# Norms and results moved to GpSimd, the last output and the first product split, and a new order of all steps

### Which function is being tuned?

```python
for l in range(2):
    m_left, m_right = h @ W_left[l].T, h @ W_right[l].T
    u_left, u_right = h @ m_left.T / 384**0.5, h @ m_right.T / 384**0.5
    u = u_left * (adj_tri + diag_mask) + u_right * adj_tri.T
    e = exp(u) * adj
    attention = e / (e.sum(axis=2, keepdims=True) + 1e-10)
    ctx = attention @ (h @ W_lin[l].T + b_lin[l])
    h = relu((ctx - mean(ctx)) / (std(ctx, ddof=1) + 1e-3) * ln_a[l] + ln_b[l])
x = layernorm(x + h)                      # "the first norm", step x1
a = q @ k.T * 384**-0.5 + adj             # 12 heads of 32
a = softmax(a), rows that are all zero give zero
x = layernorm(x + (a @ v) @ Wo.T + bo)    # "the result"
```

### Which lines change?

- The norm `x1` of each graph, and `result` of graphs 0 to 6, go from VectorE to GpSimd, with the same operation.
- Graph 7's output product, addition, statistics, result and store are done in two halves of 192 columns; its results stay on VectorE.
- The first product of all (graph 0, layer 0, first third) takes each of its two graphs by itself for its first side.
- The small eps term is computed on ScalarE, from PSUM, and has a semaphore of its own.
- The timetable is a new one, so the order of the steps changes on every engine, and with it the PSUM banks.

```diff
-                dve.bn_stats(bn[FIRST][s][:, :], bank(n, f"ctx{l}", 0, H)).then_inc(own.sem, 1)
-                dve.tensor_scalar(eps_term[s][:, :], bank(n, f"ctx{l}", H, H + 1), 1e-3, W_SCALE * 1e-3 * 1e-10,
-                                  ALU.mult, ALU.add).then_inc(dve_took.sem, 1)
+                dve.bn_stats(bn[FIRST][s][:, :], bank(n, f"ctx{l}", 0, H)).then_inc(dve_took.sem, 1)
+            def eps(n, l):
...
+                act.wait_ge(dve_took.sem, dve_took.at(n, f"ctx{l}"))
+                act.activation(eps_term[s][:, :], bank(n, f"ctx{l}", H, H + 1), ACT.Identity, bias=least_eps[:, :],
+                               scale=1e-3).then_inc(eps_ready.sem, 1)
-                dve.wait_ge(root_ready.sem, root_ready.at(n, name))
-                return dve.tensor_scalar(x1_of(n), source, moments[k][s][:, 0:1], ln_scale[k][s][:, :],
-                                         ALU.subtract, ALU.mult)
+                pool.wait_ge(root_ready.sem, root_ready.at(n, name))
+                return pool.tensor_scalar(x1_of(n), source, moments[k][s][:, 0:1], ln_scale[k][s][:, :],
+                                          ALU.subtract, ALU.mult)
+            def first_norm(n):
+                normed(n, FIRST, "sum", z[n % SETS][:, :]).then_inc(x1_ready.sem, 1)
+            def last_norm(n):
+                normed(n, LAST, "out", x1_of(n)).then_inc(result_ready.sem, 1)
+            def first_m(n):
...
+                for g in sorted(both(n), key=lambda g: x_hi_ready.at(g, "x_hi")):
+                    act_split(0, g)
+                    split_product(to[:, 1, g, :], lambda h, t: w[h][:, 0, t, :], halves_of(actT, g))
+                weight_split(n, SIDES[0][0][1])
+                split_product(to[:, 0], lambda h, t: w[h][:, 1, t, :],
+                              lambda h, t: actT[h][pair_set(n)][:, t]).then_inc(filled.sem, 1)
+            def y_half(n, k):
...
+                split_product(bank(n, f"y{k}", 0, columns), lambda h, t: oT[h][n % SETS][:, t, :],
+                              lambda h, t: w_full[h][:, O, t * H + k * columns:t * H + (k + 1) * columns])\
+                    .then_inc(filled.sem, 1)
+            def store_half(n, k):
+
+                sp.wait_ge(result_ready.sem, result_ready.at(n, f"result{k}"))
+                sp.dma_start(out[n][:, half(k)], x1_of(n)[:, half(k)]).then_inc(half_stored, 16)
-        result_ready = Signal(sem("result_ready"), simple("result"))
+        result_ready = Signal(sem("result_ready"), simple("result", *(f"result{k}" for k in range(HALVES))))
```

More of the change, by code:

```diff
@@ L45 @@
[L45 to L59, removed]
@@ L95 @@
-6:live 7:probs1 6:prob_scale 3:o_lo 6:v_bias 6:p_scale0 5:v 6:p_scale1 7:min 3:y 0:result 6:p_scale2 6:pT0 7:probs2
-3:add 7:inverse 6:pT1 7:live 5:pT0 7:prob_scale 5:v_bias 6:p_copy0 6:pT2 6:p_copy1 3:bn_out 6:p_copy2 0:store 4:add
-3:aggr_out 7:p_scale0 2:bn_out 5:pT1 1:result 2:aggr_out 5:p_copy0 2:var_out 5:pT2 6:oT 7:pT0 7:p_scale1 5:p_copy1
-3:var_out 4:bn_out 7:p_scale2 5:p_copy2 6:o_hi 4:aggr_out 3:root_out 6:o_lo 1:store 7:pT1 7:p_copy0 2:root_out 5:oT
-7:pT2 5:o_hi 4:var_out 6:y 7:v_bias 5:o_lo 3:result 2:result 7:p_copy1 7:p_copy2 7:oT 5:y 6:add 4:root_out 4:result
@@ L100 @@
-4:store 7:o_hi 6:bn_out 7:o_lo 6:aggr_out 2:store 6:var_out 5:add 7:y 5:bn_out 3:store 6:root_out 6:result 6:store
-5:aggr_out 7:add 5:var_out 7:bn_out 7:aggr_out 7:var_out 5:root_out 7:root_out 5:result 5:store 7:result 7:store
+0:load_xT 1:load_xT 0:x_hi 0:first_x_lo 0:load_w0 0:load_w1 0:w_hi0 0:w_hi1 1:x_hi 0:load_w2 2:load_xT 3:load_xT 0:w_lo0
+0:w_hi2 1:first_x_lo 0:w_lo1 2:x_hi 2:x_lo 0:load_w3 0:w_lo2 3:x_hi 0:load_w4 3:x_lo 0:m0_0 1:load_adj 0:m_hi0_0 1:masks
+0:m0_1 2:m0_0 0:w_hi3 0:m_hi0_1 0:w_hi4 0:load_adj 0:w_lo3 0:m_lo0_0 0:w_lo4 0:m0_2 0:masks 0:m_lo0_1 2:m0_1 0:load_w5
@@ new lines @@
+2:lin_bias0 3:exp0 0:zT 3:att0 0:load_w7 1:relu 1:h_hi 3:lin0 3:lin_bias0 2:ctx0 0:relu 0:h_hi 2:bn_ctx0 2:eps0 1:h_lo
+2:aggr_ctx0 3:ctx0 3:bn_ctx0 0:w_hi6 0:w_lo6 1:lin1 3:aggr_ctx0 0:w_hi7 0:h_lo 2:root_ctx0 3:root_ctx0 4:load_xT
+1:lin_bias1 2:spread0 3:eps0 3:spread0 0:m1_0 2:scale0 3:scale0 5:load_xT 2:shift_ctx0 3:shift_ctx0 0:w_lo7 0:m1_1
+3:norm0 3:zT 0:m1_2 0:m_hi1_0 0:m_lo1_0 2:norm0 2:zT 0:m_hi1_1 0:lin1 3:relu 0:m_hi1_2 0:load_w11 0:m_lo1_1 0:m_lo1_2
+1:u1 3:h_hi 0:lin_bias1 2:relu 1:mask1 2:h_hi 0:u1 0:mask1 3:h_lo 2:h_lo 0:side1 5:x_hi 1:load_x 0:load_w10 0:load_w13
@@ new lines @@
+1:side1 3:lin1 0:exp1 1:exp1 4:x_hi 3:load_x 0:edge_bias 0:att1 0:w_hi13 2:m1_0 1:att1 0:ctx1 2:m_hi1_0 0:bn_ctx1 1:ctx1
+4:x_lo 2:m1_1 2:m1_2 5:x_lo 7:load_xT 2:lin1 0:load_w12 2:m_lo1_0 1:bn_ctx1 0:w_hi11 0:aggr_ctx1 1:aggr_ctx1 0:eps1
+0:root_ctx1 1:eps1 1:root_ctx1 2:m_hi1_1 0:spread1 1:spread1 2:m_lo1_1 4:load_adj 2:m_hi1_2 0:scale1 0:shift_ctx1
+1:scale1 0:norm1 0:w_hi12 2:m_lo1_2 1:shift_ctx1 0:w_hi9 6:load_xT 2:u1 3:edge_bias 1:norm1 0:gain 2:mask1 0:sum
+5:load_adj 3:u1 1:gain 0:bn_sum 2:side1 6:x_hi 7:x_hi 2:edge_bias 4:m0_0 0:aggr_sum 0:w_lo12 4:m0_1 0:var_sum 2:exp1
@@ new lines @@
+3:mask1 4:masks 4:m_hi0_0 4:m0_2 4:m_hi0_1 4:m_lo0_0 3:side1 4:lin0 0:w_hi10 5:lin0 3:exp1 4:m_lo0_1 4:m_hi0_2 1:sum
+3:lin_bias1 5:load_x 4:m_lo0_2 6:x_lo 2:att1 0:root_sum 1:bn_sum 5:lin_bias0 0:x1 1:aggr_sum 3:att1 2:lin_bias1 4:u0
+4:mask0 5:masks 0:w_lo10 2:load_x 5:u0 3:ctx1 5:mask0 3:bn_ctx1 7:x_lo 4:side0 5:side0 4:lin_bias0 0:xT 1:var_sum 4:exp0
+2:ctx1 0:xT_hi 3:aggr_ctx1 5:exp0 4:att0 2:bn_ctx1 1:root_sum 2:aggr_ctx1 1:x1 6:m0_0 5:att0 3:root_ctx1 4:ctx0 1:xT
+1:xT_hi 5:ctx0 7:load_adj 2:eps1 6:m_hi0_0 3:eps1 0:w_lo9 4:bn_ctx0 0:xT_lo 6:m0_1 2:root_ctx1 5:bn_ctx0 3:spread1
@@ new lines @@
+6:m0_2 3:scale1 3:shift_ctx1 2:spread1 4:aggr_ctx0 4:root_ctx0 5:aggr_ctx0 6:m_lo0_0 5:eps0 6:m_hi0_1 3:norm1 7:masks
+1:xT_lo 4:eps0 2:scale1 2:shift_ctx1 3:gain 5:root_ctx0 0:qk0 0:w_lo11 0:qk_hi0 0:w_lo13 4:spread0 4:scale0 3:sum
+6:m_hi0_2 3:bn_sum 5:spread0 2:norm1 4:shift_ctx0 2:gain 0:qk1 3:aggr_sum 0:qk_lo0 6:m_lo0_1 0:qk2 0:qk_hi1 5:scale0
+5:shift_ctx0 6:m_lo0_2 6:load_adj 4:norm0 4:zT 3:var_sum 0:qk_hi2 0:qk_lo1 7:u0 6:u0 5:norm0 2:sum 0:qk_lo2 6:masks
+4:relu 6:mask0 5:zT 3:root_sum 1:direct 7:mask0 2:bn_sum 5:relu 1:scores0 4:h_hi 6:lin0 7:side0 7:exp0 1:scores1 5:h_hi
@@ new lines @@
+5:att1 6:scale0 2:qk1 6:shift_ctx0 4:att1 0:probs2 7:shift_ctx0 4:load_x 6:norm0 2:qk_hi0 6:load_x 6:zT 0:min 7:load_x
+2:qk_lo0 5:ctx1 4:lin_bias1 0:inverse 4:ctx1 0:live 6:relu 4:bn_ctx1 6:h_hi 2:qk2 6:h_lo 7:norm0 2:qk_hi1 5:bn_ctx1 7:zT
+5:eps1 5:aggr_ctx1 4:aggr_ctx1 2:qk_hi2 1:v 4:root_ctx1 5:root_ctx1 2:qk_lo1 4:eps1 2:qk_lo2 4:spread1 5:spread1
+2:direct 7:relu 5:scale1 0:prob_scale 4:scale1 4:shift_ctx1 5:shift_ctx1 1:v_bias 0:v 2:scores0 7:h_hi 0:p_scale0
+5:norm1 2:scores1 7:h_lo 0:v_bias 0:pT0 6:m1_0 2:scores2 4:norm1 1:prob_scale 6:m_hi1_0 3:direct 2:min 4:gain 0:p_copy0
@@ new lines @@
+6:m1_1 4:sum 6:m_hi1_1 1:p_scale0 6:m_lo1_0 6:m_lo1_1 2:probs0 0:p_scale1 6:m1_2 6:m_hi1_2 2:probs1 4:bn_sum 1:p_scale1
+3:residual 4:aggr_sum 6:m_lo1_2 6:lin1 6:u1 4:var_sum 6:lin_bias1 5:gain 5:sum 5:bn_sum 7:u1 4:root_sum 4:x1 1:pT0
+6:mask1 6:side1 5:aggr_sum 7:mask1 2:probs2 1:p_copy0 5:var_sum 7:side1 6:exp1 7:exp1 7:lin1 3:scores0 3:probs0
+3:scores1 5:root_sum 3:scores2 3:probs1 6:att1 2:v 7:lin_bias1 6:ctx1 2:live 2:inverse 6:bn_ctx1 6:eps1 7:att1 4:xT
+6:aggr_ctx1 5:x1 7:ctx1 1:p_scale2 2:prob_scale 5:xT 7:bn_ctx1 6:root_ctx1 7:aggr_ctx1 5:xT_hi 7:root_ctx1 3:v 6:spread1
@@ new lines @@
+1:pT1 6:scale1 0:p_scale2 4:xT_hi 5:xT_lo 7:eps1 6:shift_ctx1 7:spread1 4:edge_bias 4:xT_lo 7:scale1 7:shift_ctx1
+6:norm1 0:pT1 3:probs2 3:min 3:live 4:qk0 1:pT2 7:norm1 4:qk_hi0 3:v_bias 2:v_bias 6:gain 6:sum 1:p_copy1 4:qk_lo0
+6:bn_sum 7:gain 6:aggr_sum 6:var_sum 1:p_copy2 4:qk1 7:sum 4:qk_hi1 4:qk2 4:qk_lo1 2:p_scale0 1:oT 0:p_copy1 7:bn_sum
+7:edge_bias 6:edge_bias 0:pT2 7:aggr_sum 4:qk_hi2 1:o_hi 2:p_scale1 4:qk_lo2 3:inverse 2:pT0 1:o_lo 6:root_sum 5:direct
+7:var_sum 2:pT1 6:x1 5:scores0 5:scores1 7:root_sum 2:p_copy0 6:xT 0:residual 0:p_copy2 5:scores2 1:y 2:p_copy1 0:oT
@@ new lines @@
+7:residual 4:p_copy0 4:pT1 4:pT2 4:p_copy1 6:scores1 6:scores2 4:p_copy2 6:probs0 2:y 2:add 3:oT 7:direct 4:oT 6:v
+6:probs1 4:o_hi 6:min 7:scores0 6:probs2 4:o_lo 6:inverse 6:live 5:v 6:v_bias 3:o_hi 6:prob_scale 4:residual 5:p_scale2
+4:y 7:scores1 7:probs0 6:p_scale0 3:o_lo 7:scores2 7:min 7:v 7:probs1 7:live 6:p_scale1 6:p_scale2 5:pT0 7:probs2
+7:inverse 6:pT0 6:pT1 6:pT2 7:prob_scale 6:p_copy0 7:p_scale0 4:add 0:var_out 6:p_copy1 3:y 2:bn_out 3:add 1:bn_out
+2:aggr_out 7:p_scale1 6:p_copy2 5:pT1 6:oT 5:p_copy0 7:p_scale2 7:pT0 1:aggr_out 7:pT1 1:var_out 6:o_hi 5:pT2 7:p_copy0
@@ new lines @@
+6:o_lo 3:bn_out 7:v_bias 7:pT2 2:var_out 1:root_out 6:y 5:v_bias 7:p_copy1 7:p_copy2 0:root_out 4:bn_out 5:p_copy1
+3:aggr_out 2:root_out 0:result 5:p_copy2 6:add 7:oT 5:oT 2:result 7:o_hi 6:bn_out 2:store 3:var_out 7:o_lo 3:root_out
```

(81 more changed lines are left out.)

76 lines of the change are left out of this document (28 added, 48 removed).

### Where does the old version spend its time?

How to read it: one execution, slowest core, us unless ns; L and a number is a source line. 1 busy time by engine, 2 the same in 40 slices (tenths; PEclk the granted TensorE clock), 3 DMA queues, 4 the chain that set the end, 5 groups by cost and what they waited for, 6 DMA issues and landing times.

```text
span 192.5 us, 5896 instructions; the slowest of 8 cores (191.0 to 192.5 us)
## 1 busy us (share of the span) xinstructions
PE 179.9 (93%) x2144; PEld 136.2 (71%) x2144; DVE 146.3 (76%) x512; ACT 121.3 (63%) x363; POOL 107.9 (56%) x154
## 2 busy tenths in 40 slices
PE   5979999999999999999899999899998999899980
PEld 5768756597787767986776797768866698657740
DVE  0435548965269569897995877989999997799994
ACT  4255163959745324386962877889657989897810
POOL 3044626533483998945402677787866428657812
PEclk9999888999999999999999999999999999999998
DMA  5999940176430034003000000000000000001133
GB/s 121 266 287 345 324 158 3 41 169 205 70 113 3 0 81 99 3 0 87 3 0 0 3 0 7 0 3 0 3 0 5 2 3 0 3 0 43 44 126 123
DMA packets 7083, 13.22 MB, mean 69 GB/s; under 512 B 912, under 2 KB 5392, under 8 KB 7056
## 3 DMA queue, kind: packets, MB, share of 16 engines
q1 hardware_dynamic: 7056, 12.85, 23.2%
HBM read 11.28 MB, written 1.57 MB: 67 GB/s over the span
## 4 chain that ended last, share of the span: by engine, by line
PE 77%; DVE 13%; DMA 3%; issue 2%; SPq 1%; ACT 0%; POOLq 0%; POOL 0%; DVEq 0%
PE psum L438 52%; PE psum L516 6%; PE psum L505 6%; PE psum L569 5%; DVE scores_or_probsT L882 5%; DMA probs<-weights_dram 3%; PE psum L446 3%; PE psum L558 3%; PE psum L583 2%; PE psum L499 1%; DVE z L862 1%; DVE input_or_hT L847 1%; DVE qkT L751 1%; DVE minus_min L892 1%; DVE minus_max L882 1%
## 5 line engine op out<-in xcount | busy, mean ns | idle before, releaser
L438 PE MATMUL psum<-actT_hi,w_sides_hi 128*128 128x256 f16 x144 | 39.6, 275 | 1.7 <-DVE w_sides_lo L735 1.3
L438 PE MATMUL psum<-actT_hi,w_sides_lo 128*128 128x256 f16 x144 | 39.6, 275 | 0.0
L438 PE MATMUL psum<-actT_lo,w_sides_hi 128*128 128x256 f16 x144 | 39.6, 275 | 0.0
L685 ACT ACTIVATE probs<-scores_or_probsT,minus_max 128x128 f32<-128x128 f32 x96 | 37.1, 390 | 0.5 <-DVE minus_max L882 0.5
L1033 POOL TENSOR_TENSOR probs<-probs,prob_scale 128x512 f32<-128x512 f32 x24 | 25.2, 1072 | 11.2 <-DVE prob_scale L915 11.2
L617 ACT ACTIVATE sidesT_hi<-psum 128x512 f16<-128x512 f32 x24 | 14.1, 592 | 18.4 <-PE psum L438 18.3
L882 DVE CUSTOM_DVE_ANT_0 scores_or_probsT<-psum,edge_bias 128x128 f32<-128x128 f32 x96 | 21.8, 283 | 3.7 <-PE psum L558 3.7
L751 DVE TENSOR_TENSOR sidesT_lo<-psum,sidesT_hi 128x512 f16<-128x512 f32 x24 | 16.0, 682 | 11.3 <-ACT sidesT_hi L617 11.3
L438 PE MATMUL psum<-x1T_hi,w_sides_hi 128*128 128x256 f16 x72 | 19.6, 273 | 0.0
L438 PE MATMUL psum<-x1T_lo,w_sides_hi 128*128 128x256 f16 x72 | 19.6, 273 | 0.0
L438 PE MATMUL psum<-x1T_hi,w_sides_lo 128*128 128x256 f16 x72 | 19.6, 273 | 0.0
(11 more groups left out here) (111 smaller groups left out, 486.2 us busy)
## 6 DMA issues: line engine op xcount, KB each, us to landing
probs<-weights_dram SPq DMA_DIRECT2D x7, 384.0 KB, 8.5
scores_or_probsT<-weights_dram SPq DMA_DIRECT2D x3, 576.0 KB, 11.6
input_or_hT<-xT_dram SPq DMA_DIRECT2D x8, 192.0 KB, 3.7
x_nat<-x_dram SPq DMA_DIRECT2D x8, 192.0 KB, 4.0
adj_both<-adjs_dram SPq DMA_DIRECT2D x8, 128.0 KB, 6.8
row<-rows_dram SPq DMA_DIRECT2D x1, 960.0 KB, 13.3
out_dram<-x SPq DMA_DIRECT2D x4, 192.0 KB, 2.0
out_dram<-input_or_hT SPq DMA_DIRECT2D x4, 192.0 KB, 1.9
```

Of the source, the lines that this page charges most:

```text
L438: last = pe.matmul(to, lhs(lh, t), rhs(rh, t), start=(t == 0 and k == 0), stop=(t == HC - 1 and k == 2))
L685: last = act.activation(probs[s][:, h, :], scores_or_probsT[s][:, h, :], ACT.Exp, bias=minus_max[s][:, h:h + 1], scale=-1.0, accum_out=row ...
```

### What were the times without the change?

| | before |
|---|---|
| median of 3 runs | 193.24 us (192.43 to 193.63) |
| profiled execution, its own time | 194.25 us |
| profiled span, slowest core | 192.5 us (cores 191.0 to 192.5) |
| TensorE busy | 179.9 us (93%), 2144 matmuls |
| VectorE busy | 146.3 us (76%) |
| ScalarE busy | 121.3 us (63%) |
| GpSimd busy | 107.9 us (56%) |
| chain that ended last | TensorE 77%, VectorE 13%, DMA 3% |
| first product (m0_0 of graph 0) starts, second starts | 7.75 us, 11.36 us |
| last product starts its last matmul | 186.77 us |

### What did the forecast say?

TensorE was taken to bound the kernel nearly throughout, with VectorE close behind. From 193.2 us, 2.0 came off for an earlier last product and 3.2 was added for a longer tail: 194.4 us, range 192.0 to 196.8 us.

### Faster or slower?

The kernel now needs 4.7% more time.

The changed kernel took 202.72 us (median of four runs) against 192.87 us: ratio 1.047, 95% interval 1.0423 to 1.0517. Its runs lie between 201.71 and 203.18 us but for one of 223.39, in which two cores had a mean granted clock of 0.837 of full speed against 0.97 in the others; all comparisons here leave such runs out. It is slower by 9 us, and above the range that was forecast. Its profiled execution spans 200.0 us, where that of before spans 192.5.

A forecast was written before the change was run, and what follows sets the result against it.

The forecast's parts named there:

- GpSimd has room: GpSimd across the run: room for fifteen norms, at an estimated 0.6 to 1.0 us each by its 1.0 us 128x384 addition.
- The last result on GpSimd: End of the run: graph 5's result, whole and behind graph 7's halves on VectorE, comes about 0.9 us later.
- Six store issues behind the last norm: Stores at the end: six issues start after the last result where one did, costing about 2.3 us more.
- Relief of VectorE: Before the last product: some 10 us leave VectorE, most TensorE waits for it go, last product ends 2 us sooner.
- The new order: New timetable of steps on every engine: given no term of its own in the sum 193.2 - 2.0 + 3.2.
- Splitting the first product by graph: Start of the run: brings nothing, as the third weight part starts the second product only at 11.36 us.
- The halves of the last output: Graph 7's output at the end: the halves save nothing, as the last product is not halved.

### Why was the prediction wrong?

The main cause of the slower time: a 128x384 norm takes GpSimd 1.65 us where VectorE takes 0.47, and the results of the last graphs stand in one queue there, behind which the run ends. With the results of graphs 0 to 6 put back on VectorE alone, the changed kernel went from 202.7 to 198.5 us (ratio to the kernel before 1.047 to 1.026), and the time from the last product to the last norm from 8.51 to 5.06 us. With all eight results moved to GpSimd alone, in the old order, the kernel before lost 3% (ratio 1.032, interval 1.019 to 1.046). The loss of 9.1 us (0.047 of 192.9) divides by the runs into: 4.1 us for the results on GpSimd; 2.5 us for the order of the stores; 2.2 us for the first norms (`x1`) on GpSimd; 0.3 us for all else. Each share is good to about 1 us, an estimate from the runs of one kernel, which lie 0.6 to 1.5 us apart. The last share is a sum of two opposite parts, told below.

Step by step:

- **GpSimd has room, and a norm costs it an estimated 0.6 to 1.0 us, by a 1.0 us addition of the same shape.** This step failed, and the next one with it. The norm measured 1.65 us. An operation with one full tensor and two scalar columns cost more than one with two full tensors, so the addition was no upper bound. The Trainium skill, "GPSIMD Engine Reference", section "4.1 Engine selection", puts GpSimd at about twice VectorE's time with two inputs and near line rate with one. Here the one-input form took 3.5 times VectorE's 0.47 us, and the measurement decides.
- **The last result on GpSimd comes about 0.9 us later.** This step failed most: it came 5.5 us later, counted from the last product. The forecast priced one norm, as if GpSimd were free when the last moments come. In truth the results of seven graphs and the powers between them filled it from 180.07 to 194.53 us, 8.5 us past the last product, and one of them even held VectorE back by 1.66 us through a reused buffer. Of the 5.5 us, 3.45 went when the results were on VectorE. The other 2.05 stayed with the results on VectorE: the last graph's statistics began 2.3 us after its addition ended, behind results of three other graphs, where in the kernel before they followed at once. That part was seen in kind, and sized at a part of 0.9 us.
- **Six store issues behind the last norm cost about 2.3 us more than one.** The mechanism and the size were right: 2.4 us went when the stores alone were put in the order of the results, and 2.3 us when this was done with the results on VectorE. The working does not quite give its figure, though: four more graphs at 1.03 us for two issues make 2.1 us. And from last norm to end the time grew by 3.1 us in all; the 0.7 us that are left with the stores in order are told below.
- **Relief of VectorE lets the last product end 2 us earlier.** This failed too. The profile of the changed kernel has the last product 1.1 us earlier, but the profile of the kernel before is one with a lower TensorE clock (0.81 from 18 to 32 us, against 1.00) and 1.4 us above the median of its timed runs. By the times nothing was gained: from last product to end the changed kernel needs 8.6 us more, and it is slower by 9.1 (8.2 to 10.0), so that its last product ends some 0.5 us later, give or take 0.9. The moves themselves cost time ahead of the last product. With `x1` back on VectorE as well, in the new order, it ended 2.0 us earlier, and between 60 and 80 us TensorE was busy for 20.00 of 20 us instead of 18.61. With only `x1` moved to GpSimd, in the old order, TensorE's waits for the scores' maxima from VectorE fell from 2.7 to 1.6 us, so there was some relief; but 2.2 us of waits for GpSimd came in, and the time grew by more than 2 us. That a slower step on GpSimd lies between the norm and its transpose was left out.
- **The new order was given no gain of its own.** With all norms on VectorE and the stores in order, the rest of the change took the kernel to a ratio of 1.0014 (0.9986 to 1.0042), although 2.0 us more lie between its last product and its end. So its products end some 1.7 us earlier by the times (3.0 us by the two profiles), and the longer end takes that back. Which of the new order, the eps terms on ScalarE and the small splits earns it, no run tells apart.
- **Splitting the first product by graph brings nothing.** No run isolates it. In the profiles of five kernels with the split the product after it started between 10.60 and 11.84 us, in those of three kernels without it between 10.32 and 11.36 us. No gain is to be seen, and scatter of over 1 us hides what the split may bring.
- **The halves of the last output save nothing, as the last product is another graph's.** The trace agrees in this: the last product and the last norm are those of graph 5, whole. The halves of graph 7 were done by 189.61 us, and both their stores stood behind that norm, the second as the last of all. No run takes the halves out.

The slowdown was forecast in its direction (194.4 us, 1.2 us up), with 0.35 for a loss of over 1%. Of the 7.9 us between 1.2 and 9.1, 4.6 are the queue and the order of results at the end (5.5 against 0.9), about 2.5 the relief that did not come (about 0.5 us later against 2.0 earlier), and 0.8 the stretch behind the last norm (3.1 against 2.3). The first and largest has two parts: the cost of a norm on GpSimd was taken at a third to six tenths of its size and counted once instead of as a queue (3.45 of the 5.5 us), and the place of the last statistics behind other results on VectorE was hardly counted (2.05). The profile of the kernel before does hold the count: its eight results lie between 175.7 and 190.1 us, the last four of them behind 183.8 us.

### What carries over to other kernels?

Before work goes to another engine, price that very form of operation there, and add up all that this engine must do after the last product. In an ordered queue the end costs the sum of what stands in front, not the last piece. List the stores against the results: one store that waits for a late result holds back every finished one behind it. Undo the moves inside the new schedule one by one. Here that showed products ending about 1.7 us earlier without the moved norms, which the moved norms and the order at the end more than took back. And look at the granted clock of the profile of before, too, ahead of any reading of "earlier" from two profiles.

### What did the runs show of the hardware?

- A `tensor_scalar` of 128x384 float32 with two operations and two per-partition scalars took GpSimd 1.65 us, in 15 norms of the changed kernel (1.65 to 1.72 us by group), and VectorE 0.44 to 0.48 us in undisturbed instances; a `tensor_tensor` of that shape took GpSimd 1.00 us, and a power on a 128x1 column 0.55 us and more.
- A small VectorE operation can be held for the whole of a GpSimd one. In the changed kernel two of the eight `prob_scale` operations took 0.97 and 0.95 us against a median of 0.17 us. Each starts 0.1 us after a GpSimd product of another graph and ends with it, as in these lines of its timeline for the first of the two:

```profile
132.62 1.05 POOL L1127 TENSOR_TENSOR probs<-probs,prob_scale 128x512 f32<-128x512 f32 x1
...
132.72 0.97 DVE L969 SCALAR_TENSOR_TENSOR prob_scale<-live,inverse_sum 128x12 f32<-128x12 f32 x1
```

  With all norms on VectorE in the same order the longest of them was 0.17 us, and in the kernel before 0.32 us. The Trainium skill, "SBUF — State Buffer", section "Who interferes with whom", has a VectorE operation with two inputs in SBUF contend with GpSimd's reads, where the second to issue waits for the first to finish; the trace agrees, as both inputs of `prob_scale` lie in SBUF. GpSimd's product is there in all three kernels; what the moved norms change is when the two meet, and here they took back 1.4 us of VectorE's time in `prob_scale` (2.9 us in all against 1.5 before).
- Some 960 KB of stores behind each other moved at 316 to 408 GB/s in most quarters of a microsecond, for one core while all eight stored, and the bunch cost 2.3 to 2.4 us over one store.
- In the changed kernel with the stores in order, 3.1 us lay between last norm and end (3.0 to 3.3 on the eight cores), against 2.3 to 2.4 us in the other kernels with one store left, also in the one of the old order whose results are on GpSimd. Its last store took 2.6 us to land instead of 1.9. Why is not shown.
- Profiled spans differ by 7.5 us, where the timed ratio gives 9.1 us. The profiled execution of the changed kernel was the quickest of its runs (201.71 us against a median of 202.72), and that of the kernel before took 194.25 us against a median of 192.87. Distances within one profile, as from last product to last norm, do not suffer from this: 3.01 and 8.51 us hold on all eight cores within 0.02 us.
